# A recommendation tower with a cross network: float32 matmuls for a third product tile, and a new order in the head and step 0

## The chip, the cores and the metric

The kernel runs on one core of one Trainium2 chip. The metric is the device time of one execution in microseconds, as the median of several runs. Five engines work in parallel: TensorE (PE, matmuls; PEld its weight loads), VectorE (DVE), ScalarE (ACT), GpSimd (POOL) and SyncE (SP). ACT, POOL and SP also issue DMAs. Engines meet at semaphores; each works through its own program in order.

## The reference

```python
e = stack([tbl_f[ids[:, f]] for f in range(39)], axis=1)   # 512 x 39 x 16, rows looked up
x0 = h = e
for W in (W0, W1):              # W0: 128 x 39 x 39, W1: 128 x 39 x 128
    h = einsum('bfd,bqd,hfq->bhd', x0, h, W)
    outs.append(h)
z = sum(concatenate(outs, axis=1), axis=2)                 # 512 x 256
h = concatenate([z, dense_ctx], axis=1)                    # 512 x 272
h = relu(h @ W_top1 + b_top1)                              # 512
h = relu(h @ W_top2 + b_top2)                              # 256
y = h @ W_top3                                             # 512 x 1
```

## The kernel before, in words

The batch of 512 is worked in 16 blocks of 32 samples; a block has 32 x 16 = 512 columns (sample, d). Four blocks are a chunk of 128 samples.

**Lookup.** 32 of the 39 fields are gathered from HBM by POOL with indirect DMAs, 8 for a block (L316), into one of four `emb` buffers. The gather of block n waits only until DVE has read the buffer of block n-4. The other 7 fields are looked up on TensorE: DVE compares the ids with row numbers (`one_hot_columns`, L351, one call for a field and chunk), and PE multiplies these one-hot matrices with the tables (`look_up`, L755). Result for a chunk: 336 columns in PSUM, copied by ACT into `hot_sb` (`keep_hot`), and from there placed into `parts` by three small DMAs for a block from SP (`place_hot`, L289).

**Splitting.** Each value is held as three bf16 parts that sum to it. ACT copies `emb` to the first part (`take_first`), DVE subtracts (`take_rest`, L402), ACT rounds the second part (`take_second`), DVE makes the third (`take_third`, L407) and transposes all into `stack` (`stack_parts`, L417).

**First layer.** PE copies pairs of fields to rows with a selection matrix (`place_outer`, L790, and `place_middle`, L768), DVE multiplies them (`multiply`, L432 and L434) into two halves of three product tiles of 128 x 512. In each half, ACT rounds the tiles to float32r (`take_hi`), first the first two tiles in one instruction, then the third; DVE makes what is left (`take_lo`, L443), in the same two pieces. PE then runs nine matmuls for a half into `h1_ps`: for each tile the weights' high and low parts with the rounded tile (`layer_hi`, L801 and L802), and the high part with what is left (`layer_lo`, L808). One further matmul takes the squares (L815).

**Second layer and the top.** h1 is transposed (`turn`, L824), multiplied with the values and summed over d (`sums_of`, L833), and after four blocks 39 float32 matmuls give z2 of the chunk (L858; L986 for the last chunk), then the three dense layers (L871 to L893). These are spread over the next four steps. A float32 matmul stands in the profile as two instructions.

**Order.** It is written out by hand in one function for each engine: a head, `early_step(0)`, and `step(n)` for n = 1 to 15. In step n, DVE does `multiply(n,1)`, `take_lo(n,1)`, `multiply(n+1,0)`, `split_squares(n)`, `take_lo(n+1,0)`, `take_rest(n+2)`, `spread_rows(n+1)`, `take_third` and `stack_parts(n+2)`, and in steps 0 to 3 also 3, 5, 5 and 4 calls of `one_hot_columns` for later chunks. ACT takes the sums out of PSUM (`keep_sums`) between its copies; `take_hi(n+1,0)` has its two pieces on either side of the third of these. In the head DVE makes 4 one-hot tiles of chunk 1 before it splits block 0. Between `early_step(0)` and step 1, ACT rounds the dense weights and inputs and DVE takes the rest of them (L520); PE waits for this (`dense_split`), and for the weights `w1` and the top weights, ahead of step 1.

Of the kernel before, what the change touches and what calls it, by code (L numbers as in the profile page):

```python
# [8 lines left out]
F32 = mybir.dt.float32  # L9
# [4 lines left out]
ALU = mybir.AluOpType  # L14
# [54 lines left out]
        2: [(2, 5), (2, 6), (3, 0), (3, 1), (3, 2)], 3: [(3, 3), (3, 4), (3, 5), (3, 6)]}  # L69
LOOKED_UP = {0: MADE[0], 2: MADE[1], 3: MADE[2][:2], 4: MADE[2][2:] + MADE[3]}  # L70
TAKEN_OUT = {0: 1, 3: 2, 4: 3}
IN_HEAD = [(1, 0), (1, 1), (1, 2), (1, 3)]
RING = 10


def dlrm_cin_tower(nc, hot_tiles, table, id_first, id_rest, hot_table, hot_ids, hot_bounds, hot_iota,
                   select, place, ident, masks, w0_ab, w0_ba, w1, wtop1, wtop1_dense, b1, wtop2, b2, wtop3, dense, out):
    with ExitStack() as ctx:
# [100 lines left out]
        hot_ready = sem("hot_ready")  # L179
        select_loaded = sem("select_loaded")  # L180
# [80 lines left out]
        def _(sp):  # L261
            sp.dma_start(id_first_sb[:], id_first).then_inc(ids_loaded, DMAS_IN)
            sp.dma_start(hot_ids_sb[:], hot_ids).then_inc(hot_ids_loaded, DMAS_IN)
            sp.dma_start(hot_bounds_sb[:], hot_bounds).then_inc(hot_ids_loaded, DMAS_IN)
# [29 lines left out]
            for n in range(CHUNK_BLOCKS):  # L294
                place_hot(n, n)
# [32 lines left out]
        def _(dve):  # L328
# [47 lines left out]
            dve.wait_ge(rest_ids_loaded, DMAS_IN)  # L376
            number_rows(id_rest_sb, rows_sb[:, CHUNK_BLOCKS:BLOCKS], 4)
# [32 lines left out]
            def stack_parts(n, k, first):  # L410

                dve.wait_ge(third_part, n + 1)
                dve.wait_ge(hot_placed[k % CHUNK_BLOCKS], HOT_DMAS * (n // CHUNK_BLOCKS + 1))
# [7 lines left out]
            def multiply(n, k, h, first):  # L421
# [15 lines left out]
            def take_lo(n, h, first):  # L437

                for i, tiles in enumerate(PIECES):
                    dve.wait_ge(hi_ready, 4 * n + 2 * h + i + 1)  # L440
                    if not first:
# [3 lines left out]
                                            ALU.subtract).then_inc(lo_ready, 1)  # L445
# [16 lines left out]

            def split(n, k, first):
                take_rest(n, k, first)
                take_third(n, k)
                stack_parts(n, k, n < 2)

            def early_step(n):

                take_lo(n, 1, n == 0)  # L470
                split_squares(n)
                for c, u in MADE[n]:
                    one_hot_columns(c, u)
                take_rest(n + 1, n + 1, False)
                take_third(n + 1, n + 1)
                stack_parts(n + 1, n + 1, True)
# [40 lines left out]
            for i, (all_, parts_, low) in enumerate(((wtop1_dense_sb, wtop1_dense_hl, slice(64, 96)),  # L517
                                                     (dense_sb, dense_hl, slice(32, 64)))):
                dve.wait_ge(dense_rounded, i + 1)
# [668 lines left out]
```

## Time and profile before

| | us |
|---|---|
| median of 3 runs | 248.4 (248.09 to 248.78) |
| the profiled execution's own time | 249.69 |
| its span, first to last instruction | 247.8 |
| PE busy | 200.5 (81%) |
| DVE busy | 182.8 (74%) |
| ACT busy | 154.2 (62%) |
| POOL busy (gathers) | 136.6 (55%) |
| granted TensorE clock, mean | 0.938 |

A busy share is over the whole span; the stretches differ. The granted clock is 1.0 at 2.4 GHz and 0.5 at 1.2 GHz. The chain of waits follows the last instruction back to what released it.

### The profile page before, as it was taken

The numbers are of one execution on the slowest core, as the hardware profiler recorded it, in microseconds if no ns is written. First come the engines' busy times: TensorE is split into PE (matmuls) and PEld (weight loads), VectorE is DVE, ScalarE is ACT, GpSimd is POOL, SyncE is SP. The second block draws the span as 40 slices with busy tenths as digits, with TensorE's granted clock in tenths as the row PEclk, the third lists the DMA queues.
The fourth block names the chain that finished last, engine by engine and source line by source line (L and its number), as shares of the span: only waits on it lengthen the run. The fifth ranks groups of instructions, "written<-read, shape, count | busy, mean of one in ns | idle before, by whom it ended". The sixth has DMA issues, their size and how long they took to land.

```text
span 247.8 us, 4110 instructions
## 1 busy us (share of the span) xinstructions
PE 200.5 (81%) x1456; PEld 156.0 (63%) x1472; DVE 182.8 (74%) x265; ACT 154.2 (62%) x314; POOL 136.6 (55%) x132
## 2 busy tenths in 40 slices
PE   0552761696666695999999989999999999999995
PEld 0231440554544464877878777877877787878994
DVE  2796996789999998469898777898887789850000
ACT  2512716474766767468787878688796779655203
POOL 3787777777878887878777787777700000000000
PEclk9975996599999798599999999999999999999999
DMA  6651592001000000001010000000000000000000
GB/s 196 198 136 15 142 392 76 14 9 14 7 5 9 8 10 8 10 7 13 7 10 6 12 7 9 10 9 11 7 1 0 3 0 3 0 0 4 0 0 3
DMA packets 10985, 8.49 MB, mean 34 GB/s; under 512 B 6547, under 2 KB 10003, under 8 KB 10836
## 3 DMA queue, kind: packets, MB, share of 16 engines
q1 hardware_dynamic: 6148, 5.70, 7.3%
q0 software_dynamic: 4096, 1.06, 4.8%
q10 hardware_dynamic: 720, 1.46, 1.8%
q8 instruction: 12, 0.20, 0.3%
q14 instruction: 9, 0.07, 0.1%
HBM read 7.85 MB, written 0.01 MB: 32 GB/s over the span
## 4 chain that ended last, share of the span: by engine, by line
PE 65%; DVE 9%; issue 4%; ACT 3%; ACTq 0%; DVEq 0%
PE top_ps L858 12%; PE h_ps L801 9%; PE sums_ps L833 8%; PE h_ps L802 8%; PE h_ps L808 7%; PE h_ps L986 4%; DVE one_hot L351 3%; PE outer_ps L790 3%; PE turn_ps L824 3%; PE top_ps L884 2%; DVE products L432 2%; ACT products_hi L532 2%; PE top_ps L871 2%; PE top_ps L876 1%; PE turn_ps L768 1%
## 5 line engine op out<-in xcount | busy, mean ns | idle before, releaser
L316 POOL DMA_INDIRECT emb<-table,rows_sb x128 | 136.4, 1066 | 42.1 <-issue 38.7
L443 DVE TENSOR_TENSOR products_lo<-products,products_hi 128x1024 fp32r<-128x1024 f32 x64 | 59.4, 955 | 22.3 <-ACT products_hi L532 22.3
L532 ACT ACTIVATE products_hi<-products 128x1024 fp32r<-128x1024 f32 x64 | 51.8, 838 | 15.9 <-DVE products L432 15.6
L801 PE MATMUL h_ps<-products_hi,w_hi 128*128 128x512 f32 x96 | 44.2, 460 | 5.9 <-ACT products_hi L532 5.9
L432 DVE TENSOR_TENSOR products<-outer_ps,kept 128x1024 f32<-128x1024 f32 x32 | 38.8, 1212 | 7.8 <-ACT kept L532 4.8
L802 PE MATMUL h_ps<-products_hi,w_lo 128*128 128x512 f32 x96 | 39.2, 408 | 0.0
L858 PE MATMUL top_ps<-sums,w_sb 128*128 128x128 f32 x234 | 32.8, 287 | 4.3 <-ACT hot_sb L532 2.7
L532 ACT ACTIVATE sums<-sums_ps 128x320 f32<-128x320 f32 x61 | 26.6, 437 | 14.8 <-PE sums_ps L833 13.7
L858 PEld LDWEIGHTS top_ps<-sums,w_sb 128*128 128x128 f32 x234 | 30.6, 199 | 4.9 <-issue 4.0
L808 PE MATMUL h_ps<-products_lo,w_hi 128*128 128x512 f32 x96 | 28.1, 400 | 0.6 <-DVE products_lo L443 0.5
L801 PEld LDWEIGHTS h_ps<-products_hi,w_hi 128*128 128x128 f32 x96 | 19.2, 200 | 14.2 <-ACT products_hi L532 5.5
L833 PE MATMUL sums_ps<-diag,h1t 64*128 64x160 f32 x248 | 25.2, 322 | 0.0
L790 PE MATMUL outer_ps<-stack,select_sb 128*128 128x512 bf16 x34 | 12.0, 440 | 13.9 <-DVE stack L417 7.1
L833 PEld LDWEIGHTS sums_ps<-diag,h1t 64*128 64x128 f32 x248 | 17.8, 186 | 6.2 <-issue 4.8
L808 PEld LDWEIGHTS h_ps<-products_lo,w_hi 128*128 128x128 f32 x96 | 18.0, 191 | 5.6 <-DVE products_lo L443 1.4
L802 PEld LDWEIGHTS h_ps<-products_hi,w_lo 128*128 128x128 f32 x96 | 19.1, 199 | 3.5
L532 ACT ACTIVATE kept<-outer_ps 128x512 f32<-128x512 f32 x32 | 18.8, 587 | 2.4 <-issue 1.3
L351 DVE TENSOR_TENSOR one_hot<-hot_all,hot_rows_of_tile 128x1024 bf16<-128x1024 int16 (+1 forms) x28 | 18.1, 707 | 0.0
L824 PE MATMUL turn_ps<-ident_sb,h_sb 128*128 128x128 f32 x64 | 11.2, 303 | 6.8 <-ACT h_sb L532 6.8
L532 ACT ACTIVATE h1t<-turn_ps 128x512 f32<-128x512 f32 x16 | 9.6, 598 | 8.3 <-PE turn_ps L824 8.3
L461 DVE TENSOR_TENSOR diag<-turn_ps,masks_sb 128x640 f32<-128x640 f32 x16 | 13.1, 816 | 0.0
L824 PEld LDWEIGHTS turn_ps<-ident_sb,h_sb 128*128 128x128 f32 x64 | 8.4, 156 | 7.1 <-ACT h_sb L532 7.0
(103 smaller groups left out, 256.3 us busy)
## 6 DMA issues: line engine op xcount, KB each, us to landing
w_sb<-w SPq DMA_DIRECT2D x1, 2496.0 KB, 10.0
emb<-table,rows_sb POOLq DMA_INDIRECT x128, 2.4
wtop_sb<-wtop SPq DMA_DIRECT2D x2, 512.0 KB, 3.8
parts<-hot_sb SPq DMA_DIRECT2D x48, 7.0 KB
hot_all<-rows_dram SPq DMA_DIRECT2D x1, 672.0 KB
sums<-hot_table ACTq DMA_DIRECT2D x1, 464.0 KB, 3.7
sums<-w_ab ACTq DMA_DIRECT2D x1, 448.0 KB, 4.9
sums<-w_ba ACTq DMA_DIRECT2D x1, 448.0 KB, 5.8
```

The source lines that it names most:

```text
L316: nc.gpsimd.indirect_dma_start(emb[k][:, j, :], None, table, bass.IndirectOffsetOnAxis(ap=rows_sb[:, n, j:j + 1], axis=0),).then_inc(gathe ...
L351: nc.vector.tensor_tensor(one_hot[t % RING][:, 0:tiles, :], samples.broadcast_to([P, tiles, CHUNK]), hot_rows_of_tile[:, 0:tiles, :], ALU. ...
L432: nc.vector.tensor_tensor(products[h][:, PIECES[0], :], second.broadcast_to([P, 2, COLS]), others[:, 0:2, :], ALU.mult).then_inc(product_r ...
L443: nc.vector.tensor_tensor(products_lo[h][:, tiles, :], products[h][:, tiles, :], products_hi[h][:, tiles, :].bitcast(F32), ALU.subtract).t ...
L532: return nc.scalar.activation(out_, in_, ACT.Copy)
L790: last = nc.tensor.matmul(outer_ps[:, a, :], select_sb[:, 1 + a, :], s, start=True, stop=True)
L801: nc.tensor.matmul(h1_ps[:], w0_hi[:, w, :], hi, start=(w == 0), stop=False)
L802: nc.tensor.matmul(h1_ps[:], w0_lo[:, w, :], hi, start=False, stop=False)
L808: last = nc.tensor.matmul(h1_ps[:], w0_hi[:, PER_HALF * h + t, :], products_lo[h][:, t, :], start=False, stop=False)
L824: last = nc.tensor.transpose(turn_ps[:, g * H:(g + 1) * H], cols, ident_sb[:])
L833: last = nc.tensor.matmul(out_[r][:, g * PER_TILE * SLOTS:(g + 1) * PER_TILE * SLOTS], h1t[rows, 2 * phase + g, :], diag[k % 2][rows, :, c ...
L858: last = nc.tensor.matmul(top_ps[:, 0:CHUNK], w1_sb[:, f, :], sums[:, c % 2, f, :], start=(f == 0), stop=(f == FIELDS - 1))
```

## The change

1. For the first five blocks (`EXACT_BLOCKS` = 5) the third tile of each half is one float32 matmul of the unrounded products with the unrounded weights `w0_ab_sb`, ahead of `layer_hi`. ACT and DVE round and subtract only the first piece (two tiles). `multiply` of the next block now also waits until the layer's matmuls of the half are done (`layer_done`).
2. The seven fields of block 0 are copied by ACT from PSUM into `parts[0]` (three copies, 32 rows by 112 values) and no longer by SP's DMAs; `keep_hot(0)` comes after `take_first(0)`.
3. Head: the two small loads for the hot ids move from SP's queue to the front of ACT's; the row numbers of the later ids, and the four one-hot tiles of chunk 1, come after the split of block 0 on DVE.
4. Step 0: block 1 is split and stacked ahead of the three one-hot tiles; `take_first(1)` comes ahead of the squares on ACT.
5. The dense split moves from ahead of step 1 to the end of step 6, and PE waits for it in step 8.

```diff
+DENSE_STEP = CHUNK_BLOCKS + 2
+EXACT_BLOCKS = CHUNK_BLOCKS + 1
@@ sync
-            sp.dma_start(hot_ids_sb[:], hot_ids).then_inc(hot_ids_loaded, DMAS_IN)
-            sp.dma_start(hot_bounds_sb[:], hot_bounds).then_inc(hot_ids_loaded, DMAS_IN)
...
-            for n in range(CHUNK_BLOCKS):
+            for n in range(1, CHUNK_BLOCKS):
                 place_hot(n, n)
@@ vector
-            dve.wait_ge(rest_ids_loaded, DMAS_IN)
-            number_rows(id_rest_sb, rows_sb[:, CHUNK_BLOCKS:BLOCKS], 4)
...
+                if n:
+                    dve.wait_ge(hot_placed[k % CHUNK_BLOCKS],
+                                HOT_DMAS * (n // CHUNK_BLOCKS + (k % CHUNK_BLOCKS > 0)))
+                else:
+                    dve.wait_ge(first_placed, PARTS)
...
                     dve.wait_ge(lo_ready, 4 * (n - 1) + 2 * h + 2)
+                    if n - 1 < EXACT_BLOCKS:
+                        dve.wait_ge(layer_done, 2 * (n - 1) + h + 1)
...
-                for i, tiles in enumerate(PIECES):
+                for i, tiles in enumerate(PIECES[:1] if exact else PIECES):
...
                 take_lo(n, 1, n == 0)
+                take_rest(n + 1, n + 1, False)
                 split_squares(n)
+                take_third(n + 1, n + 1)
+                stack_parts(n + 1, n + 1, True)
                 for c, u in MADE[n]:
                     one_hot_columns(c, u)
-                take_rest(n + 1, n + 1, False)
-                take_third(n + 1, n + 1)
-                stack_parts(n + 1, n + 1, True)
...
+            split(0, 0, True)
+            dve.wait_ge(rest_ids_loaded, DMAS_IN)
+            number_rows(id_rest_sb, rows_sb[:, CHUNK_BLOCKS:BLOCKS], 4)
             dve.wait_ge(rest_rows_spread, DMAS_IN)
             for c, u in IN_HEAD:
                 one_hot_columns(c, u)
-            split(0, 0, True)
...
                 step(n, n, min(BLOCKS - 1 - n, 2))
+                if n == DENSE_STEP:
+                    split_dense()
@@ scalar
+            act.dma_start(hot_ids_sb[:], hot_ids).then_inc(hot_ids_loaded, DMAS_IN)
+            act.dma_start(hot_bounds_sb[:], hot_bounds).then_inc(hot_ids_loaded, DMAS_IN)
...
+            act.wait_ge(one_hot_used, HOT)
+            act.wait_ge(zeroed, 1 + 2 * CHUNK_BLOCKS)
+            for s in range(PARTS):
+                copy(parts[0][32 * s:32 * s + 32, FREE:FREE + HOT, :], hot_ps[0:32, s]).then_inc(first_placed, 1)
+            take_first(0, 0, 0, True)
             keep_hot(0)
-            split(0, 0, 0, True)
+            take_second(0, 0)
@@ tensor, layer_hi
+                if exact:
+                    pe.wait_ge(product_ready, 4 * n + 2 * h + 2)
+                    nc.tensor.matmul(h1_ps[:], w0_ab_sb[:, PER_HALF * h + 2, :], products[h][:, 2, :],
+                                     start=(h == 0), stop=False)
                 pe.wait_ge(hi_ready, 4 * n + 2 * h + 2)
-                for t in range(PER_HALF):
+                for t in range(PER_HALF - exact):
@@ tensor
+                if mlp and c == 0:
+                    pe.wait_ge(dense_split, 2)
...
-            pe.wait_ge(dense_split, 2)
```

## Rows read from the trace of the kernel before

**Rows 1.** Stretches of the span: busy us (instructions) of each engine, clock, DMA
```profile
56.90:70.30 13.40, 9.00 (x86) 6.52 (x87) 12.51 (x19) 8.44 (x18) 10.32 (x11) 1.00 0.09 9
...
97.10:108.00 10.90, 9.82 (x42) 8.01 (x43) 6.41 (x9) 6.42 (x14) 8.46 (x9) 0.69 0.09 9
108.00:119.00 11.00, 10.93 (x74) 8.74 (x75) 9.56 (x14) 8.72 (x18) 8.56 (x9) 1.00 0.09 9
```
**Rows 2.** Chain of waits in order of time: start us, us, what
```profile
44.60 0.69 DVE dense_hl L520
...
46.98 0.43 PE h_ps L801
...
53.38 0.70 PE h_ps L808 x3
...
111.82 1.50 PE top_ps L858 x12
...
232.71 8.92 PE h_ps L986 x78
```
**Rows 3.** PE's timeline: start us, us, what, idle time before it and its releaser
```profile
45.54 0.59 PE L790 MATMUL outer_ps<-stack,select_sb 128*128 128x512 bf16 x1 [6.79 <-DVE dense_hl L520]
...
57.62 0.66 PE L824 MATMUL turn_ps<-ident_sb,h_sb 128*128 128x128 f32 x4 [2.27 <-ACT h_sb L532]
...
98.18 2.90 PE L858 MATMUL top_ps<-sums,w_sb 128*128 128x128 f32 x12 [2.70 <-ACT hot_sb L532]
```
**Rows 4.** DVE's timeline, head to step 1
```profile
12.87 4.56 DVE L351 TENSOR_TENSOR one_hot<-hot_all,hot_rows_of_tile 128x1024 bf16<-128x1024 int16 x7
...
25.02 1.23 DVE L432 TENSOR_TENSOR products<-outer_ps,kept 128x1024 f32<-128x1024 f32 x1 [2.19 <-ACT kept L532]
...
33.56 2.06 DVE L351 TENSOR_TENSOR one_hot<-hot_all,hot_rows_of_tile 128x1024 bf16<-128x1024 int16 x3
...
36.69 0.66 DVE L417 STREAM_TRANSPOSE stack<-parts 128x256 f32<-128x256 f32 x1 [0.20 <-DVE parts L407]
38.95 1.23 DVE L432 TENSOR_TENSOR products<-outer_ps,kept 128x1024 f32<-128x1024 f32 x1 [1.60 <-ACT kept L532]
...
46.22 1.22 DVE L432 TENSOR_TENSOR products<-outer_ps,kept 128x1024 f32<-128x1024 f32 x1 [0.94 <-issue]
...
56.45 0.28 DVE L402 TENSOR_TENSOR rest<-emb,parts 128x128 f32<-128x128 f32 x1
```
**Rows 5.** DVE's timeline, steps 2 to 5
```profile
61.33 1.21 DVE L432 TENSOR_TENSOR products<-outer_ps,kept 128x1024 f32<-128x1024 f32 x1
63.66 1.83 DVE L443 TENSOR_TENSOR products_lo<-products,products_hi 128x1024 fp32r<-128x1024 f32 x2 [0.52 <-ACT products_hi L532]
...
69.35 0.69 DVE L443 TENSOR_TENSOR products_lo<-products,products_hi 128x512 fp32r<-128x512 f32 x1 [0.34 <-ACT products_hi L532]
...
95.97 0.69 DVE L443 TENSOR_TENSOR products_lo<-products,products_hi 128x512 fp32r<-128x512 f32 x1 [0.79 <-ACT products_hi L532]
96.58 0.28 DVE L402 TENSOR_TENSOR rest<-emb,parts 128x128 f32<-128x128 f32 x1
```
**Rows 6.** ACT's timeline: the lookup of chunk 0 taken out
```profile
18.11 0.45 ACT L532 ACTIVATE hot_sb<-top_ps 128x336 bf16<-128x336 f32 x1 [5.21 <-PE top_ps L755]
```
**Rows 7.** POOL's timeline: the last gather of block 3
```profile
46.42 0.95 POOL L316 DMA_INDIRECT emb<-table,rows_sb  x1 [0.30 <-issue]
```
**Rows 8.** Instructions that write or read emb: ns min/median/max, first and last start
```profile
L316 POOL DMA_INDIRECT emb<-table,rows_sb x128: 941/947/1924, 3.8 to 178.0; - x128
L532 ACT ACTIVATE parts<-emb x16: 292/300/314, 18.5 to 202.9; 128x128 bf16<-128x128 f32 x16
...
DMA to landing us min/median/max: 2.2/2.4/3.3
```
**Rows 9.** Instructions that write w_sb (w1), the same columns
```profile
L301 SPq DMA_DIRECT2D w_sb<-w x1: 432/432/432, 29.3 to 29.3; - x1
...
DMA to landing us min/median/max: 10.0/10.0/10.0
```

More of the change, by code:

```diff
@@ L179, in dlrm_cin_tower @@
         hot_ready = sem("hot_ready")
+        first_placed = sem("first_placed")
         select_loaded = sem("select_loaded")
@@ L461, in spread_rows, with split_dense @@
                 nc.vector.tensor_tensor(diag[k % 2][:], rows, mine, ALU.mult).then_inc(diag_ready, 1)
+            def split_dense():
+                for i, (all_, parts_, low) in enumerate(((wtop1_dense_sb, wtop1_dense_hl, slice(64, 96)),
+                                                         (dense_sb, dense_hl, slice(32, 64)))):
+                    dve.wait_ge(dense_rounded, i + 1)
+                    nc.vector.tensor_tensor(parts_[low], all_[low], parts_[low].bitcast(F32),
+                                            ALU.subtract).then_inc(dense_split, 1)
             def split(n, k, first):
@@ L558, in take_hi @@
             def take_hi(n, h, first, pieces=(0, 1)):
-                for i in pieces:
+                exact = n < EXACT_BLOCKS
+                for i in pieces[:1] if exact and 0 in pieces else () if exact else pieces:
                     tiles = PIECES[i]
@@ L563, in take_hi @@
                         act.wait_ge(layer_done, 2 * (n - 1) + h + 1)
-                    copy(products_hi[h][:, tiles, :], products[h][:, tiles, :]).then_inc(hi_ready, 1)
+                    copy(products_hi[h][:, tiles, :], products[h][:, tiles, :]) \
+                        .then_inc(hi_ready, 2 if exact else 1)
             def square(n, k, first):
@@ L625, in keep_y @@
                 copy(y_sb[0:1, c * CHUNK:(c + 1) * CHUNK], top_ps[0:1, 0:CHUNK]).then_inc(top_free, 1)
-            def split(n, k, use, first):
-                take_first(n, k, use, first)
-                take_second(n, k)
             def early_step(n):
                 take_hi(n, 1, n == 0)
+                take_first(n + 1, n + 1, 0, n == 0)
                 square(n, n, n == 0)
                 square_hi(n, n, n == 0)
-                take_first(n + 1, n + 1, 0, n == 0)
                 take_second(n + 1, n + 1)
@@ L722, in _ @@
                 step(n, n, (n + 1) // 2, c, c - 1 if c else None, BLOCKS - 1 - n)
+                if n == DENSE_STEP:
+                    act.wait_ge(dense_loaded, 2 * DMAS_IN)
+                    copy(wtop1_dense_hl[:], wtop1_dense_sb[:]).then_inc(dense_rounded, 1)
+                    copy(dense_hl[:], dense_sb[:]).then_inc(dense_rounded, 1)
             n, c = BLOCKS - 1, CHUNKS - 1
@@ L797, in layer_hi @@
                     pe.wait_ge(h1_ready, n)
+                exact = n < EXACT_BLOCKS
+                if exact:
+                    pe.wait_ge(product_ready, 4 * n + 2 * h + 2)
+                    nc.tensor.matmul(h1_ps[:], w0_ab_sb[:, PER_HALF * h + 2, :], products[h][:, 2, :],
+                                     start=(h == 0), stop=False)
                 pe.wait_ge(hi_ready, 4 * n + 2 * h + 2)
-                for t in range(PER_HALF):
+                for t in range(PER_HALF - exact):
                     hi, w = products_hi[h][:, t, :], PER_HALF * h + t
-                    nc.tensor.matmul(h1_ps[:], w0_hi[:, w, :], hi, start=(w == 0), stop=False)
+                    nc.tensor.matmul(h1_ps[:], w0_hi[:, w, :], hi, start=(w == 0 and not exact), stop=False)
                     nc.tensor.matmul(h1_ps[:], w0_lo[:, w, :], hi, start=False, stop=False)
@@ L806, in layer_lo @@
                 pe.wait_ge(lo_ready, 4 * n + 2 * h + 2)
-                for t in range(PER_HALF):
+                for t in range(PER_HALF - (n < EXACT_BLOCKS)):
                     last = nc.tensor.matmul(h1_ps[:], w0_hi[:, PER_HALF * h + t, :],
```

12 lines of the change are left out of this document (2 added, 10 removed).

## The prediction

> **What bounds the kernel now.** I read the busy shares by stretches first, because the page's shares average over stages that differ. From about 98 us on TensorE sets the time: between 108 and 119 us it is busy 10.93 of 11.00 us [rows 1]. In steps 1 to 4 it does not: between 56.9 and 70.3 us TensorE has 9.00 of 13.40 us and VectorE 12.51 [rows 1]. Next I read the chain of waits to find where these two regimes join. It is TensorE from 98.18 us to the end; before that it runs through VectorE's one-hot tiles, products and subtractions; and it begins at the dense split, 44.60 us [rows 2]. TensorE's own timeline gives the three waits that matter: 6.79 us for the dense split, 2.27 us in step 1 to 2, and 2.70 us ahead of z2 in step 5 [rows 3]. So the time is: when does step 5 start on TensorE (98.18 us), plus the 149.6 us from there to the span's end of 247.8, in which only TensorE work or a clock change counts. I follow VectorE's order from `multiply` to `multiply` [rows 4, 5] and recompute each start.
>
> **The price of the float32 matmul.** At the full clock three float32r matmuls of 512 columns take 0.70 us, 0.233 each [rows 2]. No float32 matmul with 512 columns is in the trace. The 78 instructions of the last z2 are 39 float32 matmuls of 128 columns in 8.92 us, 0.229 each; four times the columns is 0.91 us. In the half clock the six matmuls at 98.18 took 2.90 us, 0.48 each, so 1.93 us [rows 3]. One float32 matmul replaces three float32r ones, so TensorE gets 0.91 - 0.70 = 0.2 us more in each of ten halves, 2.1 us in all. Bounds: -0.1 (if the columns were at half this price each and only the fixed part remained large) to +1.2 us a half (half clock, against 0.70). In steps 2 to 4 this is beside VectorE: TensorE has 9.00 us in a step of 13.40. In return, it need not wait for the third rounded tile: it starts the float32 tile as soon as the product is there, while ScalarE rounds the first two tiles, and so ends its half about 1.1 us sooner.
>
> **Head, to multiply(0,0): 25.02 -> 23.45.** The row numbers of the later ids (four short VectorE instructions, some 1.1 us) leave the stretch ahead of the seven one-hot tiles, which start at 12.87 [rows 4]; what ends last there then is the broadcast of the hot ids, whose two loads go out about 0.5 us sooner on ACT's queue. ACT's own loads behind them (iota, table, w0 halves, ident) go out two issues, 0.9 us, later; the first consumer, `hot_parts`, stands behind VectorE's memsets, which come 0.5 us sooner, so nothing is lost there. I take 1.0 us sooner (bounds 0.4 and 1.6). The lookup is then out of PSUM's way from 17.1 instead of 18.11 [rows 6]. Three small copies replace three DMAs: none such is in the trace; by the nearest rows a copy is between 0.30 (128x128) [rows 8] and 0.45 us (128x336) [rows 6], and back to back they overlap by 0.1, so 0.6 to 1.1 us; I take 0.7, since 112 values is nearest to 128. First part 0.3, then rest, second, third and transpose as in step 0 now (about 1.7 us from rest to stack): stack(0) ends at 19.8. Behind it stand the 1.15 us of row numbers and the four one-hot tiles, at 0.62 to 0.65 us (seven in 4.56) [rows 4]: multiply(0,0) at 23.45. The 2.19 us for which VectorE waited there [rows 4] are now filled with the one-hot tiles. Of 3 us gained in the split 1.6 are left. POOL needs the later row numbers for its 33rd gather only, behind the one at 46.42 us [rows 7], so it doesn't see that they come at 21 us instead of 11.
>
> **Step 0, to multiply(1,0): 38.95 -> 36.05.** Now VectorE has 10.60 us from 25.02 to the end of the three one-hot tiles at 35.62. Two subtractions of a third tile go (0.61 each without their overlap, 0.69 with it [rows 5]), the split of block 1 comes in ahead (+1.2): 23.45 + 10.60 - 1.22 + 1.22 = 34.05. TensorE's order isn't changed: the lookups of these three tiles stand ahead of `place_middle(1)`. So the earlier stack does not help by itself: what is late is the last one-hot tile, then its lookup (0.45), then 1.55 us to the multiply (now 37.35 -> 38.95) [rows 4]. 34.05 + 0.45 + 1.55 = 36.05.
>
> **To multiply(1,1): 46.22 -> 40.35.** Now the diag instruction ends 4.91 us after multiply(1,0); less 0.61 is 4.30. Then stood the two dense subtractions (0.69 each, the second at 44.60) [rows 2] and a wait of 0.94 us for the copy behind TensorE's late start [rows 4]. All three go. What is late next on TensorE is w1: issued at 29.3, it took 10.0 us to land, 39.3 [rows 9]. With three DMAs fewer ahead of it on SP's queue and the lookup sooner it goes out some 2 us sooner, 37.3. Even at 39.3 it would be in time for the multiply at 40.35.
>
> **Step 1, to rest(3): 56.45 -> 51.2.** Here TensorE is the bound: it starts its turn at 40.4, when diag is there, after about 3 us with one matmul. After the 6.79 us now, it ran in the half clock (0.43 us each at 46.98) [rows 2] until about 52. I take the half clock again: turn 0.85, float32 1.7 to 1.9, four matmuls 1.7, two 0.85, outer and middle 1.2, sums 0.75, then full clock: layer 2.3, sums 0.8, ScalarE's copies 0.7: 51.2. In the full clock it would be 49.1; then ScalarE's copy of block 3 would come at 48.8, just as its gather lands (46.42 + 2.4) [rows 7, 8].
>
> **Steps 2 to 4: -1.6, -1.2, -2.0.** In each, one third-tile subtraction goes in each half (2 x 0.61), and with it the wait for its rounded tile: 0.34 us in step 2, 0.79 in step 4 [rows 5], none in step 3. Now 61.33 to rest(4) is 8.63 us; after, 7.05: subtraction from +2.33 to +3.48 (63.66 - 61.33, its 0.52 us wait stays [rows 5]), multiply to +5.24, squares, subtraction to +7.05. Then diag, stack and the one-hot tiles as now. Step 3 has 1.2 us less, step 4 2.0 (0.61, 0.61, 0.79). TensorE's part of a step is then 9.4 us against 11.4 to 12.0, and in step 4 against 9.1: nearly equal. Sum at z2: -5.25 - 1.6 - 1.2 - 2.0 = -10.0: 98.18 -> 88.2.
>
> The new `layer_done` wait costs nothing by this order: the matmuls of half 1 in step 1 end at 54.08 [rows 2], and multiply(2,1), which would wait for them, starts at 61.33 [rows 5]. multiply(2,0) is the tightest, but TensorE places the outer rows that it reads behind the same matmuls, and these end last. Behind the multiply are queued all of VectorE's later instructions, and with them everything, so a miss would show fully.
>
> **Step 5 and the rest: -1.5 and +0.4.** After 2.70 us of waiting the clock was low: 0.69 on average from 97.1 to 108 [rows 1]. The twelve z2 instructions took 2.90 us, where twelve at full clock take 1.50 [rows 2, 3]; with the turn, the outer and four matmuls 3.0 us are lost there. The wait ahead of z2 shrinks to about 1.9 us, since TensorE's half ends sooner. After 2.27 us at 57.62 the clock stayed full [rows 1, 3], after 2.70 it did not: I take half, 1.5 (bounds 0 and 3.0). The dense work, 1.05 us on ScalarE and 1.36 on VectorE, goes between steps 6 and 7, where it pushes multiply(7,1) by 1.4 us; the rounded tiles are needed 1.0 us after they are ready now, so TensorE waits 0.4 us (bounds 0 and 1.4).
>
> Sum: -10.0 - 1.5 + 0.4 = -11.1. Span 247.8 -> 236.7; with the 1.9 us outside the span (249.69 - 247.8) 238.6. The profiled execution is 1.3 us over the median of 248.4, so **237.3**. What moves a measurement less than 0.3%, 0.7 us, I call the same.
>
> **The rivals.**
> - *Full clock throughout* (steps 1 and 5): -12.0 - 3.0 + 0.4 = -14.6, 233.8. For it: fewer and shorter gaps. Against it: TensorE has two matmuls in some 4 us before step 1.
> - *Less than I add up*: the clock falls in step 4 too (float32 at 1.9 us makes TensorE late by some 1.6 us there), none of step 5's 3.0 comes back, and the head gives nothing: -10.0 + 1.6 + 0.4 + 1.0 = -7.0, 241.4.
> - *Only the moves work*: the float32 matmul costs so much that TensorE bounds steps 1 to 4; at 1.9 us throughout (the half-clock price) it is 2 x 1.2 us more a step, TensorE's 9.4 becomes 11.4: steps 2 and 3 unchanged by it, step 4 loses 2.3, step 1 2.0: -6.8 + 1.5 = -5.3, 243.
> - *Slower: the gathers become the bound.* They run without a stop from 3.8 to 178.0 us, 1.37 us each [rows 8], and none was waited for. Block 15's lands at 180.4, and its copy came at 202.9, 22 us later; with 11 us gained 11 are left. They decide from 1.37 + 11/127 = 1.46 us each. Single ones took 1.92 instead of 0.95 us [rows 8]. If VectorE's denser work brought the mean to 1.60 us, the last would land at 209.4, 17.5 us late: 255. Against it: the median gather takes 0.947 us, hardly over the least, 0.941 [rows 8], though VectorE is busy most of the time. The Trainium skill, "SBUF — State Buffer" (section "SBUF: two separate sides"), says that GpSimd cannot write the descriptors of its DMAs while VectorE runs an operation that uses both ports; by that rule this lengthening would come with denser work of VectorE. With median and least 6 ns apart, the trace bears little of it out.
>
> **How the numbers follow.** Forecast 50% (own range 235 to 239.5); full clock 15%; less 23%; only the moves 7%; slower 3%; the rest, 2%, no change. The range takes in the two neighbours: 233.5 to 242. Faster 0.95, same 0.02, slower 0.03.
>
> **What would show it.** After: no wait of several us ahead of `place_outer(1,1)`; multiply(1,0), (1,1), z2 of step 5 at 36.0, 40.4, 88; ten pairs of float32 instructions of 0.45 us each at full clock; TensorE's wait for ScalarE's rounding in steps 2 and 3 (about 2 us) ended by the products instead and shorter; granted clock above 0.938 on average; SP without block 0's three DMAs. Wrong if VectorE waits for TensorE at a multiply (`layer_done`), if ScalarE waits for gathers in steps 1 to 9, or if the one-hot broadcast comes no sooner than now.

## The result, and the profile after

The changed kernel takes **242.19 us** (median of 4 executions, 241.14 to 242.80) against 248.59 us before (4 executions, 248.09 to 248.78): ratio 0.974, 95% interval 0.970 to 0.979, so it is faster by 6.4 us. I had forecast 237.3 us and a range of 233.5 to 242.0: the direction was right, the size was not, and the time lies outside the range by 0.2 us. A second series gave 242.53 us against 249.09.

The profile's page after, its span, busy and clock lines:

```profile
span 239.6 us, 4069 instructions
PE 201.8 (84%) x1446; PEld 152.9 (64%) x1462; DVE 176.7 (74%) x255; ACT 150.0 (63%) x307; POOL 140.4 (59%) x132
...
PEclk9995995699998897999999999999999999999999
```

TensorE has 1.3 us more work than before (200.5; forecast 2.1), VectorE 6.1 us less, ScalarE 4.2 us less. Next VectorE's timeline of the changed kernel (start, us, what, idle time before), which answers to [rows 4, 5]:

```profile
12.77 4.52 DVE L355 TENSOR_TENSOR one_hot<-hot_all,hot_rows_of_tile 128x1024 bf16<-128x1024 int16 x7 [1.90 <-DMA hot_all<-rows_dram]
...
24.00 1.21 DVE L440 TENSOR_TENSOR products<-outer_ps,kept 128x1024 f32<-128x1024 f32 x1
...
36.22 1.23 DVE L440 TENSOR_TENSOR products<-outer_ps,kept 128x1024 f32<-128x1024 f32 x1 [1.85 <-ACT kept L547]
...
40.55 1.22 DVE L440 TENSOR_TENSOR products<-outer_ps,kept 128x1024 f32<-128x1024 f32 x1
...
56.14 1.21 DVE L440 TENSOR_TENSOR products<-outer_ps,kept 128x1024 f32<-128x1024 f32 x1
...
79.79 1.23 DVE L440 TENSOR_TENSOR products<-outer_ps,kept 128x1024 f32<-128x1024 f32 x1
...
88.12 0.77 DVE L452 TENSOR_TENSOR products_lo<-products,products_hi 128x512 fp32r<-128x512 f32 x1 [1.08 <-ACT products_hi L547]
```

These are multiply(0,0), (1,0), (1,1), (2,1) and (4,1). The first row shows that the one-hot tiles of chunk 0 start only 0.1 us sooner than before (12.87). The last row is what should not be there by my sum: a subtraction of a third tile in step 4, with its wait. TensorE's timeline of the same profile, which answers to [rows 3]:

```profile
38.47 0.61 PE L812 MATMUL outer_ps<-stack,select_sb 128*128 128x512 bf16 x1 [2.40 <-DMA w_sb<-w]
40.78 1.08 PE L851 MATMUL turn_ps<-ident_sb,h_sb 128*128 128x128 f32 x4 [1.70 <-DVE diag L470]
...
90.40 2.90 PE L885 MATMUL top_ps<-sums,w_sb 128*128 128x128 f32 x12 [2.77 <-ACT hot_sb L547]
...
115.98 0.59 PE L812 MATMUL outer_ps<-stack,select_sb 128*128 128x512 bf16 x2 [0.76 <-ACT kept L547]
```

The wait of 6.79 us for the dense split is gone; what is left there are 2.40 us for w1 and 1.70 us for diag. The wait ahead of z2 is as long as before (2.77, before 2.70), and z2 still runs at half clock (2.90 us). And there is a new wait of 0.76 us in step 7, behind the dense work.

All places in one table (us from the span's start; a profile each of before, of the changed kernel, and of the changed kernel again from the second series). z2 in step n is the first z2 matmul of that step.

| | before | forecast | changed | again |
|---|---|---|---|---|
| multiply(0,0) | 25.02 | 23.45 | 24.00 | 24.74 |
| multiply(1,0) | 38.95 | 36.05 | 36.22 | 36.95 |
| multiply(1,1) | 46.22 | 40.35 | 40.55 | 41.28 |
| multiply(2,1) | 61.33 | 56.1 | 56.14 | 57.39 |
| multiply(3,1) | 74.94 | 68.1 | 68.30 | 69.54 |
| multiply(4,1) | 87.48 | 79.4 | 79.79 | 81.04 |
| z2 in step 5 | 98.18 | 88.2 | 90.40 | 91.88 |
| z2 in step 6 | 111.82 | 100.3 | 102.52 | 104.21 |
| z2 in step 9 | 147.08 | 136.0 | 138.62 | 140.31 |
| span | 247.8 | 236.7 | 239.6 | 241.3 |

Up to multiply(4,1), forecast and first profile agree within 0.4 us from multiply(1,0) on. The second profile is 0.7 us later in the head, and another 0.5 to 0.6 in step 1. From multiply(4,1) to z2 in step 5 the kernel before takes 10.70 us, the changed one 10.61 and 10.84, and I had forecast 8.7.

The first profile is one of the quickest executions of the changed kernel: 241.14 us, the lowest of ten (241.14 to 242.94). The profile of before was on the slow side of its own (249.69; a longer series of 11 has its median at 249.09). So the two spans are 8.2 us apart, while the medians are 6.4 and 6.6 apart.

### The profile page after: what moved, and what is told of

Same layout as the page of the kernel before. It is cut to its first block, busy times and chain, and to the rows that moved or that the text cites. A ratio compares the mean times of both kernels' runs of the same rounds, so it can differ in the third digit from the quotient of the medians.

```text
span 239.6 us, 4069 instructions
## 1 busy us (share of the span) xinstructions
PE 201.8 (84%) x1446; PEld 152.9 (64%) x1462; DVE 176.7 (74%) x255; ACT 150.0 (63%) x307; POOL 140.4 (59%) x132
## 4 chain that ended last, share of the span: by engine, by line
PE 58%; DVE 4%; issue 4%; ACT 4%; ACTq 0%; DVEq 0%
PE top_ps L885 11%; PE sums_ps L860 7%; PE h_ps L828 7%; PE h_ps L835 6%; PE h_ps L829 6%; PE h_ps L1015 4%; PE top_ps L911 2%; PE outer_ps L812 2%; PE turn_ps L851 2%; PE top_ps L898 1%; PE top_ps L903 1%; PE h_ps L823 1%; ACT products_hi L547 1%; PE turn_ps L790 1%; DVE products L440 1%
## 5 line engine op out<-in xcount | busy, mean ns | idle before, releaser
L320 POOL DMA_INDIRECT emb<-table,rows_sb x128 | 140.2, 1095 | 42.2 <-issue 38.7
L452 DVE TENSOR_TENSOR products_lo<-products,products_hi 128x1024 fp32r<-128x1024 f32 (+1 forms) x54 | 53.2, 1007 | 21.6 <-ACT products_hi L547 19.1
L547 ACT ACTIVATE products_hi<-products 128x1024 fp32r<-128x1024 f32 (+1 forms) x54 | 46.4, 880 | 17.3 <-issue 12.1
L828 PE MATMUL h_ps<-products_hi,w_hi 128*128 128x512 f32 x86 | 41.8, 486 | 0.0
L829 PE MATMUL h_ps<-products_hi,w_lo 128*128 128x512 f32 x86 | 34.3, 399 | 0.0
L835 PE MATMUL h_ps<-products_lo,w_hi 128*128 128x512 f32 x86 | 25.9, 403 | 0.8 <-DVE products_lo L452 0.8
L828 PEld LDWEIGHTS h_ps<-products_hi,w_hi 128*128 128x128 f32 x86 | 16.6, 193 | 8.8 <-issue 3.9
L829 PEld LDWEIGHTS h_ps<-products_hi,w_lo 128*128 128x128 f32 x86 | 16.5, 192 | 5.2 <-issue 2.5
L835 PEld LDWEIGHTS h_ps<-products_lo,w_hi 128*128 128x128 f32 x86 | 16.1, 192 | 5.3 <-DVE products_lo L452 1.8
L1039 PE MATMUL sums_ps<-select_sb 128*128 128x512 bf16 x16 | 6.2, 558 | 9.7 <-DMA masks_sb<-masks 9.7
L823 PE MATMUL h_ps<-products,sums 128*128 128x512 f32 x20 | 12.2, 695 | 2.0 <-DVE products L442 2.0
```

The source lines that it names most:

```text
L320: nc.gpsimd.indirect_dma_start(emb[k][:, j, :], None, table, bass.IndirectOffsetOnAxis(ap=rows_sb[:, n, j:j + 1], axis=0),).then_inc(gathe ...
L452: nc.vector.tensor_tensor(products_lo[h][:, tiles, :], products[h][:, tiles, :], products_hi[h][:, tiles, :].bitcast(F32), ALU.subtract).t ...
L547: return nc.scalar.activation(out_, in_, ACT.Copy)
L828: nc.tensor.matmul(h1_ps[:], w0_hi[:, w, :], hi, start=(w == 0 and not exact), stop=False)
L829: nc.tensor.matmul(h1_ps[:], w0_lo[:, w, :], hi, start=False, stop=False)
L835: last = nc.tensor.matmul(h1_ps[:], w0_hi[:, PER_HALF * h + t, :], products_lo[h][:, t, :], start=False, stop=False)
```

## The experiments

Each was timed in five rounds beside the kernel before; times are medians, ratios those to the kernel before, with their 95% intervals. The experiments ran in three series on three chips (the first four, the next four, the last four), so differences of under 1 us between runs of different series, or against the first measurement, are not to be read.

**The changed kernel again.** No edit.

> The changed kernel again, unchanged, to see how its median stands to its profiled execution. Between the two profiles the span fell by 8.2 us (247.8 to 239.6), between the medians only by 6.4 (248.59 to 242.19). If the profiles are merely two single draws, the medians of this pair of series lie 6.0 to 7.0 us apart and single executions of the changed kernel spread over some 1.7 us (241.1 to 242.8). Rival: the change as it is gains the 8.2 us of the profiles and the first median was unlucky; then the difference here is above 7.5.

242.53 us (241.20 to 242.94), ratio 0.974 (0.970 to 0.978), before 249.09: 6.6 us apart, single executions spread over 1.7 us. Each profile is a single execution. VectorE's timeline of this one shows where one profile differs from the next already in the head:

```profile
13.31 1.29 DVE L355 TENSOR_TENSOR one_hot<-hot_all,hot_rows_of_tile 128x1024 bf16<-128x1024 int16 x2 [2.86 <-DMA hot_all<-rows_dram]
```

The one-hot tiles wait for the broadcast of the hot ids (2.86 us, 1.90 in the first profile) and start 0.5 us later than there, and 0.4 us later than in the kernel before.

**float32 in one half more.**

```diff
-EXACT_BLOCKS = CHUNK_BLOCKS + 1
+EXACT_HALVES = 2 * (CHUNK_BLOCKS + 1) + 1
...
-                exact = n < EXACT_BLOCKS
+                exact = 2 * n + h < EXACT_HALVES
```

> The float32 third tile also for the first half of block 5, which is multiplied, rounded and subtracted in step 4. I had counted that subtraction (0.61 us) and the wait for its rounded tile (0.79 before, 1.08 after) as gone in step 4, but it belongs to block 5 and stayed. Theory A (it alone held step 4 up): z2 in step 5 comes 1.7 to 1.9 us sooner against the changed kernel. Theory B (TensorE is the bound in step 4 as well: its sums of step 4 end at 87.1 us and ScalarE's copy of block 6's first part stands behind them, so the rest can start at 87.9 instead of 88.8): only 0.7 to 1.0 us sooner. I hold B likelier, 60 to 40.

239.60 us (238.30 to 240.86), ratio 0.963 (0.959 to 0.968): 2.9 us under the changed kernel of the same series. From multiply(4,1) (78.97) to z2 (88.00) it is 9.03 us instead of 10.61 and 10.84, so z2 comes 1.6 to 1.8 us sooner, the size that theory A gave. VectorE and TensorE in this profile:

```profile
85.05 1.23 DVE L452 TENSOR_TENSOR products_lo<-products,products_hi 128x1024 fp32r<-128x1024 f32 x1
86.39 0.29 DVE L404 TENSOR_TENSOR rest<-emb,parts 128x128 f32<-128x128 f32 x1
...
88.00 2.83 PE L885 MATMUL top_ps<-sums,w_sb 128*128 128x128 f32 x12 [1.54 <-ACT hot_sb L547]
```

The subtraction of the third tile and the wait are gone between the two rows of VectorE, and z2 follows the rest by 1.6 us as before. But the two kernels differ in a second thing, TensorE's clock at the start of step 4. The next rows are the three us ahead of multiply(4,1) (busy of PE, PEld, DVE, ACT, POOL, then clock, DMA share and GB/s). They are, in this order, of the changed kernel, of the half more, of the dense work in step 5, and of the kernel with four fillers. The last two are described below; the last has the half more as well:

```profile
76.80:79.80 3.00, 3.00 (x9) 1.73 (x9) 3.00 (x6) 1.61 (x4) 2.39 (x3) 0.52 0.10 13
76.00:79.00 3.00, 2.74 (x13) 1.73 (x13) 3.00 (x6) 1.59 (x4) 2.39 (x3) 1.00 0.09 13
76.70:79.70 3.00, 2.74 (x12) 1.74 (x13) 3.00 (x5) 1.65 (x4) 2.39 (x3) 1.00 0.10 13
77.30:80.30 3.00, 3.00 (x9) 1.71 (x8) 3.00 (x6) 1.60 (x4) 2.39 (x3) 0.52 0.10 13
```

Read at equal clock, the four give both effects. The table has the us from multiply(4,1) to VectorE's rest of block 6, which follows the subtraction (no filler or lookup that differs lies ahead of it):

| clock ahead of step 4 | third tile of block 5's first half rounded | the same in float32 |
|---|---|---|
| 0.52 | 9.02 (changed kernel) | 8.02 (with four fillers) |
| 1.00 | 8.35 (dense work in step 5) | 7.42 (the half more) |

The half more is worth 0.9 to 1.0 us at either clock, which is what theory B gave; the full clock is worth another 0.6 to 0.7. TensorE's rows in step 4 show how. At the half clock the second half's float32 tile starts without a wait (changed kernel), at the full clock TensorE has waited for the products (dense work in step 5):

```profile
82.36 1.12 PE L823 MATMUL h_ps<-products,sums 128*128 128x512 f32 x2
...
81.61 1.12 PE L823 MATMUL h_ps<-products,sums 128*128 128x512 f32 x2 [0.29 <-DVE products L442]
```

and so the wait for the rounded third tile is 1.08 us in the one and 0.50 in the other. The three profiles with the change's step 4 and a full clock ahead of it (dense work in step 5, dense work back, float32 tiles alone) all take 10.00 us to z2, the four with a half clock there 10.61 to 10.85. No run sets this clock alone, and why it falls at the end of step 3 in some executions and not in others is open.

**Dense work in step 5.** The same instructions, ahead of `take_h1t(4)` on ScalarE and behind `multiply(5,1)` on VectorE.

```diff
-DENSE_STEP = CHUNK_BLOCKS + 2
+DENSE_STEP = CHUNK_BLOCKS + 1
@@ vector, step
                 multiply(n, k, 1, False)
+                if n == DENSE_STEP:
+                    split_dense()
@@ scalar, step
                 square(n, k, False)
+                if n == DENSE_STEP:
+                    act.wait_ge(dense_loaded, 2 * DMAS_IN)
+                    copy(wtop1_dense_hl[:], wtop1_dense_sb[:]).then_inc(dense_rounded, 1)
+                    copy(dense_hl[:], dense_sb[:]).then_inc(dense_rounded, 1)
```

> The dense rounding and split in step 5 instead of between steps 6 and 7: ScalarE's two copies ahead of take_h1t, VectorE's two subtractions ahead of its third-tile work, where in the changed kernel ScalarE waits 2.60 us for the turn and VectorE 2.84 us for the rounded tiles. Theory: the dense work between steps 6 and 7 costs 0.8 us (z2 of step 6 to the one in step 9 is 36.10 us against 35.26 before, and TensorE waits 0.76 us at the outer products of step 7); in step 5 it is free, so 0.8 us less than the changed kernel. Rival: the 0.8 us is something else that lies in steps 6 to 8; then no difference, or slower, if step 5 is held by ScalarE.

240.93 us (239.89 to 241.90), ratio 0.969 (0.965 to 0.973). From z2 in step 6 (101.94) to z2 in step 9 (137.21) it takes 35.27 us, against 36.10 in both profiles of the changed kernel and 35.26 before: the 0.8 us is the dense work between steps 6 and 7, and in step 5 it is free (there ScalarE still waits 1.66 us for the turn behind it). The other kernels agree: 36.1 us with the dense work there and no float32 tile, 35.2 to 35.3 with the dense work ahead of step 1. The median fell by 1.6, the ratio by 0.5% or 1.2 us; both are more than the 0.8, within what the series tell.

**Dense work back ahead of step 1.** ScalarE's two copies go back with it, and TensorE's wait in step 8 goes.

```diff
+            split_dense()
             for n in range(EARLY, BLOCKS):
                 step(n, n, min(BLOCKS - 1 - n, 2))
...
             pe.wait_ge(top_loaded, 5 * DMAS_IN)
+            pe.wait_ge(dense_split, 2)
```

> The dense work back between early_step(0) and step 1, with TensorE waiting for it ahead of step 1; all else as in the changed kernel. My price for its place there is 1.4 us of VectorE on the path plus up to 0.9 us for the late start of TensorE and a longer half clock in step 1; minus the 0.8 us that it costs between steps 6 and 7: 1.5 us slower than the changed kernel (range 0.6 to 3). Rival, by the size of the old wait (6.79 us): 5 us slower or more.

243.20 us (241.06 to 244.21), ratio 0.977 (0.972 to 0.981): 0.7 us slower than the changed kernel. TensorE waits again:

```profile
42.67 0.58 PE L816 MATMUL outer_ps<-stack,select_sb 128*128 128x512 bf16 x1 [6.30 <-DVE dense_hl L476]
```

A wait of 6.30 us on TensorE is back, and the kernel is slower by 0.7 us, less than the intervals tell (0.972 to 0.981 against 0.970 to 0.978). multiply(1,1) stands 6.78 us behind multiply(1,0) instead of 4.33, 2.45 us lost. Of this 0.8 comes back between steps 6 and 9, where the dense work no longer is. In this profile step 1 is shorter (6.36 us from multiply(1,1) to multiply(2,0) against 7.04 and 7.61), and step 4, at full clock, too (10.00 us to z2). Against the dense work in step 5, where it is free, the old place costs 2.3 us by the medians.

**The float32 tiles alone**, on the kernel before (the diff is the float32 part of the change, nothing else).

> The kernel before with only the float32 third tiles of the first five blocks (and the wait for layer_done); head, step 0, placing and dense work as before. By the rows of before it takes 0.61 us of subtraction out of each half that is on VectorE's path: steps 2 and 3 give 1.6 and 1.2, step 4 0.6 at most, the head and step 0 some 1.2, step 1 little, since TensorE bounds it there. Theory: 3.5 to 4.5 us faster than before. Rival: TensorE's 0.2 us more in each half and the half clock of step 1 eat it; under 2 us.

**The moves alone**, the changed kernel with

```diff
-EXACT_BLOCKS = CHUNK_BLOCKS + 1
+EXACT_BLOCKS = 0
```

> The changed kernel with no float32 blocks (EXACT_BLOCKS = 0): head, step 0, placing in PSUM's place and the moved dense work alone. If the two parts add up, this and the run with the float32 tiles alone make together the 6.6 us: 2.0 to 3.0 us faster than before. Rival: the moves are worth their 6.79 us wait; then over 5 us faster.

244.73 us (243.78 to 245.97), ratio 0.988 (0.982 to 0.994), and 246.60 us (245.29 to 248.23), ratio 0.993 (0.989 to 0.997), against 248.89. By the medians 4.2 and 2.3 us, together 6.5, which is what the whole change gives; by the ratios 3.0 and 1.7, together 4.7. With intervals of 1 to 1.4 us each, both fit; the float32 tiles are the larger part by either count, though the intervals overlap. In the profile of the float32 tiles alone, steps 2 and 3 take 12.14 and 11.51 us from multiply to multiply, against 13.61 and 12.54 before, 13.59 and 12.54 with the moves alone, and 12.16 and 11.49 in the changed kernel: that part is wholly the float32 tiles'.

**Fillers ahead of z2.** Eight bf16 matmuls more in step 5 of the changed kernel, behind the wait for the last sums.

```diff
                     pe.wait_ge(sums_ready, SUMS * CHUNK_BLOCKS * (c + 1))
+                    if c == 0:
+                        keep_warm(8)
```

> Eight more bf16 matmuls of 512 columns on TensorE in step 5, in the gap ahead of z2 (into sums_ps, whose readers are done), in the changed kernel. They fill 1.7 of the 2.8 us. In all profiles so far z2 there takes 2.8 to 2.9 us for twelve instructions instead of 1.5, also where the gap is only 1.54 us. Theory A: the half clock at z2 comes from the gap; with the filler z2 takes 1.5 us and the kernel is 1.4 us faster. Theory B: what counts is what TensorE did earlier in step 4 too, and the filler comes too late: z2 still 2.8 us, though the full clock comes back sooner behind it; 0 to 0.7 us. I hold B likelier.

239.39 us (238.70 to 240.53), ratio 0.965 (0.959 to 0.971). TensorE's timeline:

```profile
88.84 1.90 PE L1041 MATMUL sums_ps<-select_sb 128*128 128x512 bf16 x8 [1.04 <-ACT sums L547]
90.58 1.54 PE L887 MATMUL top_ps<-sums,w_sb 128*128 128x128 f32 x12
```

z2 takes 1.54 us instead of 2.90, the granted clock is 1.00 from 82 to 98 us, and z2 in step 6 follows z2 in step 5 by 10.67 us instead of 12.12 and 12.33. Theory A, not the one I held likelier: what TensorE does in the gap sets the clock at z2. The other profiles bear it out. In the ten without a filler there, with gaps of 1.54 to 2.77 us, z2 takes 2.81 to 2.90 us. In the four with fillers in it, or with a gap of 0.95, it takes 1.54 to 1.58. The profile shows 1.5 to 1.7 us; the ratio fell by 0.9%, 2.1 us, the median by 3.1 against a series on another chip.

**The three together.** float32 in the half more, dense work in step 5, and the fourth lookup taken out sooner:

```diff
                 keep_sums(n - 1, k - 1, sums_c, [3])
+                if n == 4:
+                    keep_hot(TAKEN_OUT[n])
...
-                if n in TAKEN_OUT:
+                if n in TAKEN_OUT and n != 4:
```

> The changed kernel with the float32 tile also for the first half of block 5, the dense work in step 5, and the fourth lookup (keep_hot(3)) taken out of PSUM straight behind the sums of step 4, ahead of block 6's second part and h1, so that z2 can start sooner. The first two gave 2.9 and 1.6 us by themselves. The third lets z2 start when the last sums are out, 1.3 us sooner, if the lookup holds it up alone. Theory: 4.5 + 1.0 = 5.5 us under the changed kernel, 237. Rival: the savings overlap, since z2's start is held by VectorE's rest of block 6 through the same list: 4 us, 238.5.

237.52 us (236.40 to 238.83), ratio 0.959 (0.953 to 0.964). TensorE at z2:

```profile
87.64 1.58 PE L887 MATMUL top_ps<-sums,w_sb 128*128 128x128 f32 x12 [0.95 <-ACT hot_sb L547]
```

From multiply(4,1) (79.45) it is 8.19 us, 0.8 less than with the half more alone; the gap is 0.95 us, and z2 runs at full clock without a filler (one profile).

**And four fillers.** In the same gap of that kernel, behind the third sums.

```diff
+                    if c == 0:
+                        pe.wait_ge(sums_ready, SUMS * CHUNK_BLOCKS - 1)
+                        keep_warm(4)
                     pe.wait_ge(sums_ready, SUMS * CHUNK_BLOCKS * (c + 1))
```

> The best kernel so far (float32 also in the first half of block 5, dense work in step 5, the fourth lookup taken out sooner) with four filler matmuls of 512 columns in step 5 behind the third sums, ahead of z2. With eight fillers the changed kernel kept the full clock in step 5 and was 3.1 us faster. Here the gap is only about 1 us and the profiled execution kept the full clock by itself. Theory: some executions still lose it; the median falls by 0 to 1.0 us, to 237.0. Rival: the fillers are in the way of z2; up to 0.5 us slower.

237.55 us (236.18 to 237.99), ratio 0.955 (0.951 to 0.960). No difference that can be told from the run without them.

**And twelve around the start of step 1.**

```diff
                 early_step(n)
+            keep_warm(7)
             pe.wait_ge(w1_loaded, DMAS_IN)
...
                 place_outer(n, k, 1, False)
+                if n == EARLY:
+                    keep_warm(5)
```

> The same with twelve more fillers of 512 columns on TensorE around the start of step 1: seven ahead of the wait for w1, five behind place_outer(1,1), in the 2.40 and 1.70 us of its waits there. In the changed kernel the clock is half from about 36 to 47 us and step 1 takes 7.0 us from multiply(1,1) to multiply(2,0), which I had priced from the half clock. Theory: with the full clock the float32 tile takes 0.9 instead of 1.7 us, and step 1 is 1.5 to 2 us shorter, down to the landing of block 3's gather; 235.5. Rival: the gathers or the clock's slow return leave nothing, or the fillers at the half clock push place_outer(1,1) and with it multiply(1,1): 0 to 1 us slower.

235.71 us (235.35 to 236.20), ratio 0.949 (0.945 to 0.953): 1.8 us less, and the spread of single executions falls from 1.8 to 0.85 us. First TensorE's timeline of this kernel:

```profile
35.71 3.12 PE L1046 MATMUL sums_ps<-select_sb 128*128 128x512 bf16 x7
39.09 0.39 PE L814 MATMUL outer_ps<-stack,select_sb 128*128 128x512 bf16 x1 [0.26 <-DMA w_sb<-w]
39.31 1.24 PE L1046 MATMUL sums_ps<-select_sb 128*128 128x512 bf16 x5
40.59 0.63 PE L853 MATMUL turn_ps<-ident_sb,h_sb 128*128 128x128 f32 x4
```

Then two stretches of it (busy of PE, PEld, DVE, ACT, POOL, then clock, DMA share and GB/s):

```profile
36.00:42.00 6.00, 5.71 (x20) 2.23 (x19) 5.34 (x6) 3.31 (x6) 4.55 (x5) 0.78 0.32 104
42.00:48.00 6.00, 5.62 (x28) 3.30 (x28) 4.94 (x8) 4.56 (x8) 4.71 (x5) 1.00 0.09 14
```

and the same two of the kernel with only the four:

```profile
36.00:42.00 6.00, 1.70 (x10) 1.03 (x10) 4.63 (x5) 3.32 (x7) 4.48 (x6) 0.50 0.33 119
42.00:48.00 6.00, 6.00 (x22) 3.53 (x21) 3.30 (x6) 2.94 (x6) 4.56 (x5) 0.66 0.10 16
```

The fillers still begin at the half clock (7 in 3.12 us), but by 40.6 us the clock is full, when step 1's turn and its float32 tile come. From multiply(1,1) to multiply(2,0) it is 5.29 us instead of 7.02 with only the four; the other profiles with the moved dense work and no such fillers have 6.12 to 7.62. ScalarE's first part of block 3 comes at 48.95 in this profile, near where I had put the landing of its gather (48.8), but behind a wait of 0.60 us for TensorE's sums: the gather is not seen to hold it.

**Placing and step 0 as before.** The diff takes back edit 2 of the change and edit 4.

> The changed kernel with two edits undone: block 0's seven fields again placed by SP's three DMAs behind keep_hot(0), and in step 0 the one-hot tiles again ahead of the split of block 1 (and take_first(1) behind the squares). Theory: the DMAs let stack(0) start 1.7 us later (issue at 18.9, the third some 1.3 us behind the first, 1.7 us to land), the old step 0 costs 0.5 us (12.68 us from multiply(0,0) to multiply(1,0) in the kernel with only the float32 tiles, 12.22 in the changed one): 2.2 us slower than the changed kernel. Rival: the row numbers and one-hot tiles behind the stack set multiply(0,0) anyway or the waits further on take it up: under 1 us.

244.32 us (243.06 to 245.68), ratio 0.983 (0.978 to 0.989): 1.8 to 2.1 us slower than the changed kernel by the medians, 2.2 by the ratios. VectorE waits for the three DMAs:

```profile
21.69 0.66 DVE L419 STREAM_TRANSPOSE stack<-parts 128x256 f32<-128x256 f32 x1 [2.48 <-DMA parts<-hot_sb]
```

The copies out of PSUM save this wait of 2.48 us less some 0.7 us that they take themselves. multiply(0,0) is at 25.66, 13.22 us behind the start of the one-hot tiles for chunk 0, against 11.23 and 11.43 in the two profiles of the changed kernel: 1.8 to 2.0 us, forecast 1.7. Step 0 takes 12.64 us instead of 12.22, the 0.4 us of edit 4.

**Each float32 matmul twice.** The third tile's part is counted twice in this kernel's first layer.

```diff
+                    for rep in range(2):
                         nc.tensor.matmul(h1_ps[:], w0_ab_sb[:, PER_HALF * h + 2, :], products[h][:, 2, :],
```

> The changed kernel with each of the ten float32 matmuls done twice (the third tile's part is counted twice in the first layer). One takes 0.93 us at the full clock in the profile (58.01 to 58.94) and 1.7 at the half. Theory: hidden in steps 2 and 3, where TensorE waits about 1 us before its second half and 1.6 us before its turn, exposed in steps 1 and 4, where TensorE is the bound: 4 to 6 us slower than the changed kernel. Rival 1, all beside VectorE: under 1 us. Rival 2, all exposed: 9 us or more.

244.57 us (243.75 to 245.32), ratio 0.985 (0.980 to 0.989): 2.0 to 2.4 us slower than the changed kernel by the medians, 2.7 by the ratios, less than I expected. In TensorE's timeline of this kernel the four instructions of one half

```profile
59.87 1.98 PE L824 MATMUL h_ps<-products,sums 128*128 128x512 f32 x4
```

start 2.05 us ahead of the half's first `w_lo` matmul (61.92), where the two of the changed kernel start 1.19 us ahead of theirs (58.01 to 59.20): one float32 matmul of 512 columns costs 0.86 us at full clock. Ten of them would be 8.6 us. By the places, step 3 took none of its 1.7 us, step 2 0.5, step 1 1.0 and step 4 0.4 (against the second profile of the changed kernel, whose clock was half ahead of step 4; against the 10.00 us at full clock, as here, it is 1.25). So two thirds to three quarters of the added work lay beside other work, and a float32 matmul dearer by its whole price would have cost 2 to 3 us.

## Why the prediction was wrong, point by point

- **What bounds the kernel**: right. Steps 1 to 4 are VectorE's, from step 5 on it is TensorE, and only the start of z2 counts.
- **The float32 matmul's price**: right. 0.91 us forecast, 0.86 measured at full clock; it is hidden in steps 2 and 3 too, and no multiply of steps 2 to 4 waited for `layer_done`.
- **Steps 0, 1, 2 and 3**: right in the differences. From multiply(0,0) on: 12.2 us, forecast 12.6; 4.33, forecast 4.30; 15.6 (16.1 in the second profile), forecast 15.75; then 12.16 and 11.49, forecast 12.0 and 11.3.
- **The head**: mis-sized. I took 1.6 us; the profiles show 1.0 and 0.3. Of the 1.6, 1.0 was to come ahead of the one-hot tiles: I named the broadcast of the hot ids as what would end last and let it come as much sooner as its loads and VectorE's row numbers. This term gave nothing. In the twelve profiles with the moved loads these tiles start at 12.30 to 13.31 us, in the two without at 12.78 and 12.87, which is the sign of being wrong that I had named. What came is ScalarE's placing with the new order behind it: multiply(0,0) stands 11.2 to 11.4 us behind the start of the tiles instead of 12.15. The ids were ready sooner, and did not help. SyncE's queue, in the changed kernel:

```profile
4.40 0.40 SPq L271 DMA_DIRECT2D rows_dram<-hot_rows  x1
...
9.02 0.39 SPq L279 DMA_DIRECT2D hot_all<-rows_dram  x1
```

and before:

```profile
6.16 0.32 SPq L267 DMA_DIRECT2D rows_dram<-hot_rows  x1
...
8.61 0.39 SPq L275 DMA_DIRECT2D hot_all<-rows_dram  x1
```

  The small write went out 1.8 us sooner and was done 0.4 us later: 4.6 us instead of 2.4. It now runs beside the large loads of ScalarE's queue, which start 0.9 us later than before. That these loads are what slowed it is my reading; no run took them away. The Trainium skill says in "DMA: Bandwidth & Descriptors" (section "Issuing engines are not separate DMA queues") that DMAs of all issuing engines run on the same 16 engines and interleave, which speaks for it.
- **Step 4**: the step that failed. I took 2.0 us ("0.61, 0.61, 0.79"); it gave nothing: 10.61 and 10.84 us instead of 10.70. The second half-step of step n works on block n+1. In step 4 that is block 5, which the change leaves as it was, so its subtraction (0.61) and the wait for its rounded tile (0.79) stayed: 1.4 of the 2.0 were never in the change. I had the row, 95.97 us in [rows 5], and had put it down to block 4. The other 0.6 was lost to TensorE: with the clock half ahead of step 4 (0.52 in the three us before it) TensorE came late, and the wait grew to 1.08 and 1.39 us. With the same step 4 and a full clock there it is 10.00 us, in three profiles. The half more gives 0.9 to 1.0 us at either clock.
- **Step 5's clock**: 1.5 us forecast, 1.5 and 1.3 found (12.12 and 12.33 us to the next z2, before 13.64), but not by the way I named. The gap ahead of z2 did not shrink, since step 4 didn't; z2 ran at half clock as before; the full clock only came back sooner behind it. The number is luck: the float32 tiles alone still have 13.54 us there and the moves alone 12.34, and no run shows why.
- **The dense work in step 7**: 0.4 us forecast, 0.8 measured. I looked at the rounded tiles for the second half. TensorE waits earlier, for ScalarE's copy of the outer product that it is about to overwrite (0.76 us).
- **From profile to median**: I took 1.3 us off, since the profile of before stood that far above its median of three. A longer series has its median at 249.09, so 0.6 of it would have been right; this puts my number 0.7 us too low. The first profile of the changed kernel stood 1.05 us under its median instead of above it. So of the 4.9 us between 237.3 and 242.19 only 2.9 are in its span (239.6 against 236.7), and 2.35 are this term; the time outside the span, 1.5 us instead of 1.9, takes 0.4 back.
- **The gathers**: no bound. Their median is 0.945 us, the last starts at 181.2 us, and ScalarE takes block 15's first part at 194.5.

Sum of the misses against the second profile: head 1.3, step 0 to 4 together 0.2 to 0.3, step 4's end 2.1, clock 0.2, dense 0.4, the end of the span 0.3; 4.6 us of span (236.7 to 241.3). Of the rivals the nearest was "less than I add up" (241.4). Its mechanism happened in part: the clock was half ahead of step 4 and TensorE late there, by 0.6 to 0.9 us and not 1.6, and the head's first term gave nothing; but 1.3 to 1.5 of step 5's 3.0 us did come back. Without the 1.4 us of block 5 the same sum gives 238.7, still 3.5 us under the time: most of the rest is the clock ahead of step 4, the head, and the way from the profile to the median.

## What to carry to other kernels

In a software pipeline, write down for every instruction of a step which block it works on before you let an edit "of the first n blocks" take it away; the last block of the edit has its first half in the step before, and the step in which the edit ends has the other kind in it. Before you put a stage's difference between two runs down to the edit, look at TensorE's clock ahead of it in both. A long wait on an engine that isn't the bound says little about its price: a wait of 6.30 us on TensorE moved multiply(1,1) by 2.45 us, and the kernel by 0.7 to 2.3 us, as the work behind it is put elsewhere. And where TensorE comes to its bound stretch from a gap, the clock belongs to the gap's price: a few matmuls without use in the gap gave some 1.5 us here, and 1.8 in step 1.

## What the runs showed of the hardware that I had not expected

Filler matmuls in a gap can keep the full clock behind it. With a gap of 2.77 us z2 had a granted clock of 0.50; with one of 1.54 us it still took 2.83 us for twelve instructions; with 0.95 us, or with eight fillers in it, it took 1.58 and 1.54 us. Fillers that themselves ran at the half clock (seven in 3.12 us) were followed by the full clock by the time it was needed. Kernels whose steps 3 are alike on TensorE had a clock of 0.52 ahead of step 4 in some profiles and of 1.00 in others. That the full clock follows work agrees with what the Trainium skill says in "TensorE: Matmul & The Clock Gate" (section "What's actually happening"): the throttled clock is the default, and activity releases it.

The kernel with all of these, 235.71 us against 248.89, is 13.2 us faster than before, and 6.2 (by the ratios) to 6.8 us (by the medians of two series) faster than the change by itself.
